# A fused attention and expert kernel: diagonal blocks streamed only to the diagonal, one head of each pair mirrored, and the first group's parts made in halves

## Chip, cores and metric

One core of one Trainium2 chip runs the kernel. The metric is the device time of one execution in microseconds; lower is better.

## What is computed

One transformer layer: differential attention, a layer norm, a mixture of experts with per-expert capacity, and another layer norm, on X of 2 x 1024 tokens of 128 features. Cut to what matters here:

```python
Q, K, V = proj(Wq), proj(Wk), proj(Wv)        # 2 batches, 16 heads, 1024 tokens, 16 features
Q1, Q2 = jnp.split(Q, 2, axis=-1)             # 8 features each: two score maps per head
K1, K2 = jnp.split(K, 2, axis=-1)
causal = jnp.tril(jnp.ones((n, n), bool))
A1 = jnp.where(causal, einsum('bhnd,bhmd->bhnm', Q1, K1) * scaling, -inf)
A2 = jnp.where(causal, einsum('bhnd,bhmd->bhnm', Q2, K2) * scaling, -inf)
attn = softmax(A1) - lam * softmax(A2)
O = einsum('bhnm,bhmd->bhnd', attn, V)        # then RMS norm, Wo, residual, layer norm
# then 8 experts (gelu, 128 -> 256 -> 128), each taking its 256 best tokens, residual, layer norm
```

## The kernel before

**Groups and maps.** The attention goes by 16 groups (G); a group is two heads of one batch, that is four score maps (MAPS, index c; c // 2 is the head). Q and K are split into three bfloat16 parts whose products are summed by stacking them on the contraction rows, 72 of them (ROWS), 74 with the two rows that carry the negated row maximum (SROWS). A matmul of this stage has 32 output partitions (COLS = 4 strips, here called lanes), so four of them, one per lane, fill a bank's 128 partitions.

**Streams.** TensorE runs an order that the function plan() writes out beforehand (PE_ORDER), merged from three streams. Stream a: max units (max_unit, line 1280), raw scores of one query tile of 128 rows against the keys up to it, in four banks (NRING); VectorE takes their row maxima (take_max: line 967 adds the causal mask and takes the maximum where a unit holds the diagonal, line 971 takes a plain maximum). After a group's last max unit VectorE negates and splits the maxima in two bfloat16 parts (lines 979, 983, 986), the shift unit turns them (line 1290), VectorE copies them out (line 993), and SyncE writes them as the two more rows of that group's Q (shift(g), line 658). Stream b: score units (score_unit, line 1302), keys on the partitions, in three banks; ScalarE takes exp of them into one of six slots (line 869). Stream p: products with V (products, line 1329, float32), whose four maps lie in the four lanes. When a group's half is summed, ScalarE copies it (line 846), TensorE transposes it (out_unit, line 1312), ScalarE copies it again (line 853), and GpSimd normalises it (lines 755, 768, 775).

**Diagonal.** A tile of 128 queries against the same 128 keys needs only its triangle. Before the change every block is streamed whole, all four lanes over the same columns; the maxima get the mask `causal` added on VectorE, and the exponentials are masked by one affine_select of GpSimd over all four maps (line 782), which the tile's products wait for (s_mask). Eight of a group's twelve score tiles (masked(j)) and eight of its max tiles hold a diagonal block. Where such a block is wider than 256 columns a unit is one map, else it is two or four.

**Planner.** plan() simulates the engines with fixed costs (w / 2.4 ns for a unit's columns, w / 0.96 for VectorE, 650 ns for a mask) and picks at each step the ready stream with the earliest due time. The four engines' orders come from it; at run time they meet by semaphores: s_afill, s_afree, s_bfill, s_bfree, s_mask and others, one increment per unit, by the unit's last matmul.

**The start.** The first group's q and k are projected first (line 1259, into one bank), split into three parts by ScalarE and VectorE in turn (hi, line 809; rest, line 934; mid, line 802; low, line 927), stored to DRAM by SyncE (line 634) and loaded again in the layout of the matmuls (lines 667 to 674). Meanwhile TensorE projects the other groups' q and k (line 1232) with fills between (keep_busy, line 1244), then takes up the first max units at line 1280 with one projection of Q and K or of V (line 1236) after every second. The last fill ahead of the first max unit has 512 columns. The parts of the others are stored by lines 641 and loaded by 651 and 652.

After the last group comes the expert part, lines 1416 and 1432 on TensorE, not touched by the change.

## Time and profile before

| | |
|---|---|
| runs | 592.6 us median of 3 (592.5 to 594.36) |
| profiled execution | 595.3 us, its span 593.6 us |
| TensorE busy | 577.2 us, 97% |
| VectorE busy | 513.4 us, 86% |
| ScalarE busy | 411.8 us, 69% |
| GpSimd busy | 157.6 us, 27% |

The attention is some 440 us of the span, the expert part the last 133 us. PE is TensorE's matmuls, PEld its weight loads, DVE VectorE, ACT ScalarE, POOL GpSimd, SP SyncE. Times of rows are in microseconds from the start of the span. Matmuls are pipelined: a row's duration is from its start until its results are written, so neighbours overlap, and the pace is read from one start to the next.

### The profile page before, as it was taken

To read this page: it belongs to the slowest core of one execution; us is meant where nothing else is said; L and a number is where in the kernel's file an instruction comes from. 1 tells how busy PE (TensorE), PEld (TensorE's weight loads), DVE (VectorE), ACT (ScalarE), POOL (GpSimd) and SP (SyncE) were. 2 spreads that over 40 slices of the span, in tenths; PEclk is the share of its full clock that TensorE was granted. 3 is DMA by queue.
4 is the path that set the end of the run, shared out by engine and by line. 5 is a ranking of instruction groups with operands and counts; after the bars stand their busy time and mean duration, and the time that the engine had idled before them with its cause. 6 is when DMAs were issued, how large, how long until landed. Compare 5 with 4: busy or idle time off the path is not lost.

```text
span 593.6 us, 22842 instructions
## 1 busy us (share of the span) xinstructions
PE 577.2 (97%) x9541; PEld 352.0 (59%) x9541; DVE 513.4 (86%) x1855; ACT 411.8 (69%) x816; POOL 157.6 (27%) x245
## 2 busy tenths in 40 slices
PE   9999999999999999999999999999899999999995
PEld 5333656565665556656556565656465464369994
DVE  4899999999999999999999999999968534779997
ACT  4864877978879788787978879788875757650000
POOL 4882041141431414323152231514413100000000
PEclk9999999999999999999999999999998999999998
DMA  5686720220202202021120211200000000000010
GB/s 155 182 272 199 221 84 20 67 70 17 83 13 74 63 24 84 4 83 50 38 83 5 83 38 49 83 4 4 3 2 3 0 1 0 2 0 2 19 37 19
DMA packets 18551, 33.24 MB, mean 56 GB/s; under 512 B 3712, under 2 KB 14592, under 8 KB 16288
## 3 DMA queue, kind: packets, MB, share of 16 engines
q1 hardware_dynamic: 18304, 31.65, 17.5%
q8 instruction: 75, 1.23, 0.9%
q14 instruction: 28, 0.23, 0.1%
q10 hardware_dynamic: 144, 0.13, 0.1%
HBM read 24.17 MB, written 7.34 MB: 53 GB/s over the span
## 4 chain that ended last, share of the span: by engine, by line
PE 78%; DVE 14%; DMA 3%; ACT 2%; issue 2%; POOL 0%; SPq 0%; DVEq 0%; ACTq 0%; POOLq 0%
PE bank L1302 20%; PE bank L1280 19%; PE bank L1329 19%; PE bank L1416 8%; DVE o_all L1207 6%; PE bank L1312 3%; PE bank L1232 3%; DMA arena<-mT 2%; DVE m_raw L971 2%; ACT arena L869 2%; DVE rest L967 1%; PE bank L1355 1%; PE bank L1432 1%; DVE o_all L1077 1%; DVE stats L1068 1%
## 5 line engine op out<-in xcount | busy, mean ns | idle before, releaser
L869 ACT ACTIVATE arena<-bank 128x512 f32<-128x512 f32 (+1 forms) x608 | 305.7, 588 | 64.5 <-PE bank L1302 62.8
L1280 PE MATMUL bank<-arena 72*32 72x512 bf16 (+3 forms) x3072 | 225.9, 326 | 0.0
L1302 PE MATMUL bank<-arena 74*32 74x512 bf16 (+3 forms) x3072 | 221.3, 327 | 2.6 <-DMA arena<-mT 1.2
L967 DVE CUSTOM_DVE_ANT_0 rest<-bank,causal 128x512 bf16<-128x512 f32 (+3 forms) x512 | 217.1, 482 | 4.2 <-PE bank L1280 3.4
L971 DVE TENSOR_REDUCE m_raw<-bank 128x1 f32<-128x512 f32 x256 | 164.6, 679 | 19.5 <-PE bank L1280 19.0
L1329 PE MATMUL bank<-arena 128*32 128x256 f32 (+2 forms) x2304 | 179.4, 381 | 1.6 <-POOL arena L782 1.3
L782 POOL TENSOR_SCALAR_AFFINE_SELECT arena<-arena 128x512 f32<-128x512 f32 x128 | 82.2, 648 | 285.0 <-ACT arena L869 284.7
L1302 PEld LDWEIGHTS bank<-arena 74*32 74x32 bf16 x3072 | 82.7, 95 | 67.4 <-ACT arena L869 23.8
L1280 PEld LDWEIGHTS bank<-arena 72*32 72x32 bf16 x3072 | 82.3, 96 | 58.4 <-issue 12.4
L1329 PEld LDWEIGHTS bank<-arena 128*32 128x32 f32 x2304 | 75.9, 110 | 37.8 <-issue 5.2
L1432 PE MATMUL bank<-w,arena 128*128 128x128 f32 x512 | 58.0, 276 | 1.8 <-DVE o_all L1207 1.8
L1416 PE MATMUL bank<-xT,w 128*128 128x512 f32 x128 | 58.4, 603 | 1.0 <-ACT arena L853 0.7
L1432 PEld LDWEIGHTS bank<-w,arena 128*128 128x128 f32 x512 | 57.6, 192 | 2.0 <-DVE o_all L1207 2.0
L899 ACT ACTIVATE arena<-bank 128x512 f32<-128x512 f32 x64 | 38.1, 598 | 22.3 <-PE bank L1416 22.2
L912 ACT ACTIVATE rstd<-rstd 128x4 f32<-128x4 f32 (+2 forms) x5 | 1.0, 204 | 59.7 <-DVE rstd L1073 59.7
L967 DVE DVE_READ_ACCUMULATOR2_ANT m_raw<- 128x1 f32 x512 | 41.4, 81 | 0.0
L1416 PEld LDWEIGHTS bank<-xT,w 128*128 128x128 f32 x128 | 22.9, 191 | 23.6 <-issue 20.6
L1207 DVE SCALAR_TENSOR_TENSOR o_all<-bank,gate,o_all 128x128 f32<-128x128 f32 x112 | 32.2, 345 | 3.6
L846 ACT ACTIVATE arena<-bank 128x512 f32<-128x512 f32 x32 | 19.6, 612 | 7.3 <-PE bank L1329 7.3
L853 ACT ACTIVATE arena<-bank 128x512 f32<-128x512 f32 x32 | 17.5, 595 | 6.8 <-PE bank L1312 6.8
L1312 PEld LDWEIGHTS bank<-ident,arena 128*128 128x128 f32 x128 | 14.3, 145 | 12.4 <-issue 12.4
L1312 PE MATMUL bank<-ident,arena 128*128 128x128 f32 x128 | 18.3, 289 | 0.0
(142 smaller groups left out, 354.2 us busy)
## 6 DMA issues: line engine op xcount, KB each, us to landing
arena<-parts SPq DMA_DIRECT2D x90, 192.0 KB
parts<-arena SPq DMA_DIRECT2D x12, 384.0 KB, 6.2
arena<-first SPq DMA_DIRECT2D x12, 96.0 KB
parts<-arena SPq DMA_DIRECT2D x4, 288.0 KB, 4.5
w<-in_W SPq DMA_DIRECT2D x1, 1024.0 KB, 5.8
out<-o_all SPq DMA_DIRECT2D x3, 256.0 KB, 2.3
xT<-in_XT SPq DMA_DIRECT2D x2, 256.0 KB, 4.0
xT<-in_XT SPq DMA_DIRECT2D x1, 512.0 KB, 3.6
```

Source lines behind the costliest of these rows:

```text
L782: nc.gpsimd.affine_select(out=probs[slot][:, :, 0:P], in_=probs[slot][:, :, 0:P], compare_op=ALU.is_ge, fill=0.0, base=0, pattern=[[0, MAP ...
L869: nc.scalar.activation(probs[tile % NSLOT][:, c0:c1, 0:z - a], ring_b[idx % NRING_B][:, 0:(c1 - c0) * (z - a)].rearrange("p (c n) -> p c n ...
L899: nc.scalar.activation(hT[e][:, f, n0:n0 + BANK], bank[5 + i % 3][:, :], ACT.Gelu).then_inc(s_gelu, 1)
L967: last = nc.vector.tensor_tensor_reduce(out=summed[:, slot, here], in0=src[:, here], in1=causal[:, BANK - w:BANK], scale=1.0, scalar=-3.0e ...
L971: return nc.vector.tensor_reduce(out=to[:, c0:c1], in_=src[:, 0:(c1 - c0) * w].rearrange("p (c k) -> p c k", k=w), axis=AX.X, op=ALU.max)
L1207: last = V.scalar_tensor_tensor(out=y[:, t, :], in0=bank[Y_BANKS[i % len(Y_BANKS)]][:, (t - t0) * D:(t - t0 + 1) * D], scalar=gate[:, t, e ...
L1280: last = nc.tensor.matmul(ring_a[idx % NRING][32 * j:32 * (j + 1), at:at + z - a], operand(q_op, first_q, g, ROWS, c, i * P + 32 * j, i * ...
L1302: last = nc.tensor.matmul(ring_b[idx % NRING_B][32 * j:32 * (j + 1), at:at + z - a], operand(k_op, first_k, g, SROWS, c, s * P + 32 * j, s ...
L1312: last = nc.tensor.transpose(ring_b[idx % NRING_B][:, t * P:(t + 1) * P], oT[:, half * BANK + t * P:half * BANK + (t + 1) * P], ident[:, :])
L1329: last = nc.tensor.matmul(pv[32 * c:32 * c + 32, a - half * BANK:z - half * BANK], v_grp[:, g % NBUF, c // 2, s, :], probs[tile % NSLOT][: ...
L1416: nc.tensor.matmul(bank[5 + i % 3][:, :], w1[:, e, f * P:(f + 1) * P], xT[:, n0:n0 + BANK], start=True, stop=True).then_inc(s_hid, 1)
L1432: last = nc.tensor.matmul(dst[:, (t - t0) * D:(t - t0 + 1) * D], hT[e][:, f, t * P:(t + 1) * P], w2[:, e, f, :], start=f == 0, stop=f == 1)
```

## The change

- Every block that holds a diagonal is streamed only as far as a lane needs it: lane j of 128 rows needs 32, 64, 96 or 128 columns of the last 128. In maps 2 and 3, the second head (mirrored(c)), the four strips of 32 rows lie in reverse order on the partitions, so that the lane that has the long part in one map has the short one in the next. The maps are taken in the order 0, 2, 1, 3 (MAP_ORDER, taken), and in_turn issues a unit's matmuls with the lane first that has had the fewest columns.
- What goes with a mirrored head is mirrored too: a second mask (causal2), a second unit matrix for the shift (identb2, so the shift unit has four matmuls that sum into two lanes' outputs), the values on the partitions (the V projection is now eight matmuls of 32 rows, in four lanes), and the mask of the exponentials. GpSimd selects over maps 0 and 1 only and multiplies maps 2 and 3, as integers, by a 0/1 table (keep). plan() gets the shorter columns and 1000 ns for a mask.
- Scores of a mirrored or shortened block leave old numbers in the bank's unused columns. They are masked afterwards; where a bank has held the sums of an out unit (sums_in), the first score unit over it is streamed whole.
- Since lanes end at different times, every unit's last matmul of each lane increments the semaphore, four per unit.
- The first group's q and k are projected, split and waited for in two halves of 256 columns in two banks; the last fill ahead of the first max unit has 128 columns instead of 512. Three small loads are added: causal2 on ScalarE's queue at the start, identb2 and keep on SyncE's queue after the first group's loads.

```diff
+MAP_ORDER = (0, 2, 1, 3)
+def taken(c0, c1):
+    if c1 - c0 == MAPS:
+        return slice(0, MAPS), [(c, c) for c in MAP_ORDER]
+    if c1 - c0 == 2:
+        return slice(c0 // 2, MAPS, 2), [(c0 // 2 + 2 * k, k) for k in range(2)]
+    return slice(MAP_ORDER[c0], MAP_ORDER[c0] + 1), [(MAP_ORDER[c0], 0)]
+def mirrored(c):
+    return c // 2 == 1
...
             w = width(what)
-            now += w / 2.4 + matmul
+            now += (w - (48 * (what[3] - what[2]) if holds_diagonal(what) else 0)) / 2.4 + matmul
             before_vector(max(dve, now + fill))
...
                 if masked(j):
-                    pool = max(pool, act + 250) + 650
+                    pool = max(pool, act + 250) + 1000
                     mask_done[t] = pool + 50
...
         m_neg = sb("m_neg", [P, MAPS * NT])
-        m_parts = sb("m_parts", [P, 2, MAPS * NT], BF16)
+        m_parts = sb("m_parts", [P, 2, 3 * MAPS * NT], BF16)
+        m_half = MAPS * NT // 2
+        def m_part(r):
+            return m_parts[:, r, :].rearrange("p (h z) -> p h z", z=3 * m_half)[:, :, 0:m_half]
...
                 sp.dma_start(*first_k_rows(1, r)).then_inc(s_half[1], 16)
+            sp.dma_start(identb2[:, :].bitcast(I32), c_ident2).then_inc(s_mirror, 16)
+            sp.dma_start(keep, c_keep).then_inc(s_mirror, 16)
             for m, v in enumerate((lq1, lk1, lq2, lk2)):
             for u in range(N_EARLY_QK):
-                sp.wait_ge(s_lo, u + 2)
+                sp.wait_ge(s_lo, u + 3)
                 store(u)
...
+            first_mask = True
             for kind, g, what in POOL_ORDER:
                     waited(s_bfree, B_THROUGH[g, what])
-                    nc.gpsimd.affine_select(out=probs[slot][:, :, 0:P], in_=probs[slot][:, :, 0:P], compare_op=ALU.is_ge,
-                                            fill=0.0, base=0, pattern=[[0, MAPS], [1, P]],
-                                            channel_multiplier=-1).then_inc(s_mask, 1)
+                    nc.gpsimd.affine_select(out=probs[slot][:, 0:2, 0:P], in_=probs[slot][:, 0:2, 0:P], compare_op=ALU.is_ge,
+                                            fill=0.0, base=0, pattern=[[0, 2], [1, P]], channel_multiplier=-1)
+                    if first_mask:
+                        pool.wait_ge(s_mirror, 32)
+                        first_mask = False
+                    nc.gpsimd.tensor_tensor(out=probs[slot][:, 2:4, 0:P].bitcast(I32), in0=probs[slot][:, 2:4, 0:P].bitcast(I32),
+                                            in1=keep.unsqueeze(1).broadcast_to([P, 2, P]), op=ALU.mult).then_inc(s_mask, 1)
                 elif kind == "values":
...
             def mid(k):
+                act.wait_ge(s_rest, k + 2)
+                nc.scalar.activation(early(k)[0][:, 1, :], rest[:, k % 2, :], ACT.Copy).then_inc(s_mid, 1)
+            act.wait_ge(s_gproj, 1)
+            for c in HALVES:
+                nc.scalar.activation(group_sb[:, 0, c], group_half(c), ACT.Copy).then_inc(s_hi, 1)
+            for k, c in enumerate(HALVES):
                 act.wait_ge(s_rest, k + 1)
-                nc.scalar.activation(early(k)[0][:, 1, :], rest[:, k % 2, :], ACT.Copy).then_inc(s_mid, 1)
-            for k in range(1 + N_EARLY_QK):
-                if k:
-                    act.wait_ge(s_proj, k)
-                else:
-                    act.wait_ge(s_gproj, 1)
+                nc.scalar.activation(group_sb[:, 1, c], rest[:, 0, c], ACT.Copy).then_inc(s_mid, 1)
+            for k in range(1, 1 + N_EARLY_QK):
+                act.wait_ge(s_proj, k)
                 nc.scalar.activation(early(k)[0][:, 0, :], early(k)[1][:, :], ACT.Copy).then_inc(s_hi, 1)
-                if k >= 1:
+                if k >= 2:
                     mid(k - 1)
...
             def low(k):
-                dve.wait_ge(s_mid, k + 1)
+                dve.wait_ge(s_mid, k + 2)
                 nc.vector.tensor_tensor(out=early(k)[0][:, 2, :], in0=rest[:, k % 2, :], in1=early(k)[0][:, 1, :],
-            for k in range(1 + N_EARLY_QK):
+            for k, c in enumerate(HALVES):
                 dve.wait_ge(s_hi, k + 1)
+                nc.vector.tensor_tensor(out=rest[:, 0, c], in0=group_half(c), in1=group_sb[:, 0, c], op=ALU.subtract).then_inc(s_rest, 1)
+            for k, c in enumerate(HALVES):
+                dve.wait_ge(s_mid, k + 1)
+                nc.vector.tensor_tensor(out=group_sb[:, 2, c], in0=rest[:, 0, c], in1=group_sb[:, 1, c], op=ALU.subtract).then_inc(s_lo, 1)
+            for k in range(1, 1 + N_EARLY_QK):
+                dve.wait_ge(s_hi, k + 2)
                 if k >= 2:
-                    dve.wait_ge(s_lo, k - 1)
+                    dve.wait_ge(s_lo, k)
                 nc.vector.tensor_tensor(out=rest[:, k % 2, :], in0=early(k)[1][:, :], in1=early(k)[0][:, 0, :],
                                         op=ALU.subtract).then_inc(s_rest, 1)
-                if k >= 1:
+                if k >= 2:
                     low(k - 1)
...
             dve.wait_ge(s_const, 3)
+            dve.wait_ge(s_causal2, 16)
                 to = m_raw[:, g % 2, :, i, n] if g else first_m[:, i // 4, :, i % 4, n]
+                these, places = taken(c0, c1)
                 if holds_diagonal(unit):
-                    for c in range(c0, c1):
-                        here = slice((c - c0) * w, (c - c0 + 1) * w)
+                    for c, k in places:
+                        here = slice(k * w, (k + 1) * w)
                         last = nc.vector.tensor_tensor_reduce(out=summed[:, slot, here], in0=src[:, here],
-                                                              in1=causal[:, BANK - w:BANK], scale=1.0, scalar=-3.0e38,
-                                                              op0=ALU.add, op1=ALU.max, accum_out=to[:, c:c + 1])
+                                                              in1=(causal2 if mirrored(c) else causal)[:, BANK - w:BANK], scale=1.0,
+                                                              scalar=-3.0e38, op0=ALU.add, op1=ALU.max, accum_out=to[:, c:c + 1])
                     return last
-                return nc.vector.tensor_reduce(out=to[:, c0:c1], in_=src[:, 0:(c1 - c0) * w].rearrange("p (c k) -> p c k", k=w),
+                return nc.vector.tensor_reduce(out=to[:, these], in_=src[:, 0:(c1 - c0) * w].rearrange("p (c k) -> p c k", k=w),
                                                axis=AX.X, op=ALU.max)
...
                     t = i - N_QK
-                    nc.tensor.matmul(dst[:, 0:2 * DH * H], xT[:, t * P:(t + 1) * P], wv[:, :],
-                                     start=True, stop=True).then_inc(s_vproj, 1)
+                    heads_of = wv[:, :].rearrange("p (g h d) -> p g h d", g=GB, h=2)
+                    for h in range(2):
+                        for j in range(COLS):
+                            b = t * P + 32 * (COLS - 1 - j if h else j)
+                            at = dst[32 * j:32 * (j + 1), h * DH * H:(h + 1) * DH * H].rearrange("p (g d) -> p g d", g=GB)
+                            last = nc.tensor.matmul(at, xT[:, b:b + 32], heads_of[:, :, h, :], start=True, stop=True)
+                    last.then_inc(s_vproj, 1)
                 nc.tensor.matmul(bank[0][:, 0:P], ones[:, :], ones[:, :], start=True, stop=True)
-            def keep_busy(cols, dst=bank[0]):
-                nc.tensor.matmul(dst[:, 0:cols], wq[:, 0:P], xT[:, 0:cols], start=True, stop=True)
+            def keep_busy(cols, dst=bank[0], at=0):
+                nc.tensor.matmul(dst[:, at:at + cols], wq[:, 0:P], xT[:, 0:cols], start=True, stop=True)
...
                         pe.wait_ge(s_xrest, 16)
-                    last = nc.tensor.matmul(bank[1][64 * j + 32 * h:64 * j + 32 * (h + 1), :], w[:, 0:MAPS * DH],
-                                            xT[:, h * BANK:(h + 1) * BANK], start=True, stop=True)
+                    for c in HALVES:
+                        last = nc.tensor.matmul(group_half(c)[64 * j + 32 * h:64 * j + 32 * (h + 1), :], w[:, 0:MAPS * DH],
+                                                xT[:, h * BANK + c.start:h * BANK + c.stop], start=True, stop=True)
             last.then_inc(s_gproj, 1)
             for i in range(PROJ_BANKS, PROJ_FIRST - 1):
-                keep_busy(PIECE)
+                keep_busy(PIECE, bank[2 + i // 2 % 2], i % 2 * PIECE)
                 projection(i)
             pe.wait_ge(s_x2, 16 * 2)
-            keep_busy(PIECE)
+            keep_busy(PIECE, bank[1], PIECE)
             projection(PROJ_FIRST - 1)
-            keep_busy(BANK)
+            keep_busy(P, bank[0], BANK - P)
+            lanes = [0] * COLS
+            sums_in = [[[False] * BANK for j in range(COLS)] for k in range(NRING_B)]
+            def in_turn(columns):
+                at = 0
+                for j in sorted(range(COLS), key=lambda j: (lanes[j], columns[j])):
+                    at = max(at, lanes[j])
+                    lanes[j] = at + columns[j]
+                    yield j
                     pe.wait_ge(s_afree, idx - NRING + 1)
-                for c in range(c0, c1):
-                    at = (c - c0) * (z - a)
-                    for j in range(COLS):
-                        last = nc.tensor.matmul(ring_a[idx % NRING][32 * j:32 * (j + 1), at:at + z - a],
-                                                operand(q_op, first_q, g, ROWS, c, i * P + 32 * j, i * P + 32 * (j + 1)),
-                                                operand(k_op, first_k, g, ROWS, c, a, z), start=True, stop=True)
-                last.then_inc(s_afill, 1)
+                places = taken(c0, c1)[1]
+                for c, k in places:
+                    rows = [COLS - 1 - j if mirrored(c) else j for j in range(COLS)]
+                    cols = [z - a - (P - 32 * (b + 1) if holds_diagonal(unit) else 0) for b in rows]
+                    for j in in_turn(cols):
+                        q0, at = i * P + 32 * rows[j], k * (z - a)
+                        last = nc.tensor.matmul(ring_a[idx % NRING][32 * j:32 * (j + 1), at:at + cols[j]],
+                                                operand(q_op, first_q, g, ROWS, c, q0, q0 + 32),
+                                                operand(k_op, first_k, g, ROWS, c, a, a + cols[j]), start=True, stop=True)
+                        if (c, k) == places[-1]:
+                            last.then_inc(s_afill, 1)
                 pe.wait_ge(s_afree, idx - NRING + 1)
-                for r in range(2):
-                    last = nc.tensor.matmul(ring_a[idx % NRING][MAPS * NT * r:MAPS * NT * (r + 1), 0:P], m_parts[:, r, :], identb[:, :],
-                                            start=True, stop=True)
-                last.then_inc(s_afill, 1)
+                if g == 0:
+                    pe.wait_ge(s_mirror, 32)
+                for h, unit_matrix in enumerate((identb, identb2)):
+                    for r in range(2):
+                        last = nc.tensor.matmul(ring_a[idx % NRING][MAPS * NT * r:MAPS * NT * (r + 1), 0:P],
+                                                m_parts[:, r, MAPS * NT * h:MAPS * NT * (h + 1)], unit_matrix[:, :],
+                                                start=h == 0, stop=h == 1)
+                        last.then_inc(s_afill, 1)
                     pe.wait_ge(s_bfree, idx - NRING_B + 1)
-                for c in range(c0, c1):
-                    at = (c - c0) * (z - a)
-                    for j in range(COLS):
-                        last = nc.tensor.matmul(ring_b[idx % NRING_B][32 * j:32 * (j + 1), at:at + z - a],
-                                                operand(k_op, first_k, g, SROWS, c, s * P + 32 * j, s * P + 32 * (j + 1)),
-                                                operand(q_op, first_q, g, SROWS, c, a, z), start=True, stop=True)
-                last.then_inc(s_bfill, 1)
+                places = taken(c0, c1)[1]
+                for c, k in places:
+                    rows = [COLS - 1 - j if mirrored(c) else j for j in range(COLS)]
+                    at = k * (z - a)
+                    skip = [32 * b if a == P * s else 0 for b in rows]
+                    skip = [0 if any(sums_in[idx % NRING_B][j][at:at + skip[j]]) else skip[j] for j in range(COLS)]
+                    for j in in_turn([z - a - x for x in skip]):
+                        k0 = s * P + 32 * rows[j]
+                        sums_in[idx % NRING_B][j][at + skip[j]:at + z - a] = [False] * (z - a - skip[j])
+                        last = nc.tensor.matmul(ring_b[idx % NRING_B][32 * j:32 * (j + 1), at + skip[j]:at + z - a],
+                                                operand(k_op, first_k, g, SROWS, c, k0, k0 + 32),
+                                                operand(q_op, first_q, g, SROWS, c, a + skip[j], z), start=True, stop=True)
+                        if (c, k) == places[-1]:
+                            last.then_inc(s_bfill, 1)
...
                                                oT[:, half * BANK + t * P:half * BANK + (t + 1) * P], ident[:, :])
-                last.then_inc(s_bfill, 1)
+                    last.then_inc(s_bfill, 1)
+                lanes[:] = [0] * COLS
+                sums_in[idx % NRING_B] = [[True] * BANK for j in range(COLS)]
```

## Rows read from the trace of the kernel before

**Rows 1.** The profile page: busy time of the matmuls.

```profile
PE 577.2 (97%) x9541; PEld 352.0 (59%) x9541; DVE 513.4 (86%) x1855; ACT 411.8 (69%) x816; POOL 157.6 (27%) x245
```

**Rows 2.** Busy time by stretch: us, engines (instructions), granted clock, DMA share, GB/s.

```profile
52.00:102.40 50.40, 50.26 (x1068) 29.92 (x1072) 49.72 (x179) 40.49 (x82) 13.05 (x22) 1.00 0.40 113
102.40:402.00 299.60, 298.21 (x6422) 178.74 (x6416) 282.35 (x1018) 249.64 (x504) 90.72 (x153) 1.00 0.17 51
402.00:420.70 18.70, 18.70 (x405) 10.75 (x398) 17.39 (x68) 15.62 (x32) 4.91 (x9) 1.00 0.02 4
420.70:460.10 39.40, 36.86 (x566) 22.01 (x558) 30.66 (x76) 27.43 (x58) 14.22 (x20) 0.96 0.01 3
```

**Rows 3.** The same view, one period (PE, PEld, DVE, ACT, POOL).

```profile
127.38:152.36 24.98, 24.98 (x544) 15.02 (x538) 23.67 (x88) 20.82 (x42) 7.75 (x14) 1.00 0.17 51
```

**Rows 4.** VectorE's waits, 102.4 to 427: us in total, times, longest.

```profile
DVE m_raw L971 <- PE bank L1280: 17.6, 14, 1.6
```

**Rows 5.** Timeline of TensorE from 130.3: start, us, line, tiles, shape, count.

```profile
130.43 0.40 PE L1280 MATMUL bank<-arena 72*32 72x128 bf16 x16
130.65 0.40 PE L1302 MATMUL bank<-arena 74*32 74x256 bf16 x8
```

**Rows 6.** Matmuls of single lines in 96.90:96.93 (first two) and 96.95:97.00: ns min/median/max.

```profile
L1302 PE MATMUL bank<-arena x2: 326/326/326, 96.9 to 96.9; 74*32 74x384 bf16 x2
L1290 PE MATMUL bank<-identb,m_parts x2: 219/219/219, 96.9 to 96.9; 128*32 128x128 bf16 x2
...
L1302 PE MATMUL bank<-arena x4: 326/326/326, 96.9 to 97.0; 74*32 74x384 bf16 x4
```

**Rows 7.** Groups by form: count | busy us, mean ns of one | idle before.

```profile
L1280 PE MATMUL bank<-arena 72*32 72x128 bf16 x512 | 12.7, 218 | 0.0
```

**Rows 8.** Timeline of all engines, 107 to 112, around one group's transposes.

```profile
107.46 1.07 PE L1329 MATMUL bank<-arena 128*32 128x512 f32 x8
...
108.46 1.09 PE L1312 MATMUL bank<-ident,arena 128*128 128x128 f32 x8
...
109.48 0.40 PE L1302 MATMUL bank<-arena 74*32 74x512 bf16 x4
...
110.15 0.69 DVE L971 TENSOR_REDUCE m_raw<-bank 128x1 f32<-128x512 f32 x1 [1.26 <-PE bank L1280]
```

**Rows 9.** TensorE's waits, 420.7 to 460.1.

```profile
PEld bank L1302 <- ACT arena L869: 5.0, 16, 0.4
```

**Rows 10.** Timeline of the start; the last row is the first scores.

```profile
10.69 1.53 SPq L667 DMA_DIRECT2D arena<-first  x2
...
12.26 2.05 SPq L670 DMA_DIRECT2D arena<-first  x3
...
18.09 0.61 PE L1280 MATMUL bank<-arena 72*32 72x512 bf16 x8
...
52.00 0.62 PE L1302 MATMUL bank<-arena 74*32 74x512 bf16 x8 [0.71 <-DMA arena<-mT]
```

**Rows 11.** Waits of SyncE's queue, 0 to 60.

```profile
SPq L658 <- DVE m_raw L971: 0.9, 1, 0.9
```

**Rows 12.** The chain that ended last, 0 to 60: start, us, what.

```profile
1.26 4.21 DMA wq<-in_WqT
...
10.85 0.43 PE bank L1244 x2
...
17.30 0.86 PE bank L1244 x2
...
20.30 0.63 PE bank L1236 x2
```

**Rows 13.** Groups by form of GpSimd.

```profile
L782 POOL TENSOR_SCALAR_AFFINE_SELECT arena<-arena 128x512 f32<-128x512 f32 x128 | 82.2, 648 | 285.0 <-ACT arena L869 284.7
...
L755 POOL TENSOR_TENSOR arena<-arena,rinv 128x512 f32<-128x512 f32 x16 | 16.9, 1055 | 4.4 <-DVE rinv L998 4.4
...
L775 POOL TENSOR_TENSOR o_all<-arena,o_two 128x256 f32<-128x256 f32 x16 | 11.7, 733 | 0.4 <-POOL o_two L768 0.4
```

45 lines of the change are left out of this document (31 added, 14 removed).

## Prediction

> **What bounds the kernel now.** I read the page's busy shares, then the stretches of each engine by stage, then one period of the steady state, then who waits for whom. TensorE is busy 97% of the span [rows 1]. By stage [rows 2]: from 102.4 to 402 us, where the sixteen groups follow each other, TensorE is busy 298.21 of 299.60 us and VectorE 282.35; between 52 and 102.4 VectorE is busy 49.72 of 50.40 us, so both are full; from 420.7 to 460.1 there are no maxima left and neither is full. One period, from one group's transposes out to the next one's, is 24.98 us: TensorE 24.98 busy, VectorE 23.67, ScalarE 20.82, GpSimd 7.75 [rows 3]. So TensorE bounds the period, and VectorE lies only 1.31 us under it. Nearly all of that slack is one stall: between 102.4 and 427 us VectorE waits 14 times for the max matmuls, 17.6 us together [rows 4], 1.26 us each. The whole gain of the change has to fit into that stall.
>
> **The diagonal blocks on TensorE.** The work is paid by columns: sixteen matmuls of 128 columns take the 0.22 us from 130.43 to 130.65 [rows 5], that is four lanes (the four strips of 32 output partitions) side by side, four matmuls each, 55 ns per matmul, or 2.3 columns per ns. (2.4 columns per ns is the upper of the clock's two levels, and the granted clock is 1.00 in this stretch [rows 3].) After the change a diagonal block's lanes stream 32, 64, 96 and 128 columns instead of 128 each. One head is mirrored, so over an ordinary and a mirrored map each lane saves 96 columns, 48 per map. A group has 8 diagonal blocks of maxima and 8 of scores, with 4 maps each: 64 x 48 = 3072 columns per lane, at 2.4 per ns 1.28 us per period.
>
> This needs lanes that run on their own, each starting its next matmul while others still stream. The trace has one place with unequal lanes: the shift unit uses two of four. Between 96.90 and 96.93 us two matmuls of line 1290 start and, of the next score unit, two of four; the other two start after 96.95 [rows 6]. So free lanes go ahead, even ahead of the program's order, and the busy ones follow. I take the lanes as independent.
>
> What could stay of the saving? The trace's shortest tiled matmul has 128 columns [rows 5, 7]; of 32 columns it shows none. Bounds: from 13 ns (pure streaming) up to 55 ns, the start to start of 128 columns. At the upper bound the four units per period whose blocks are 128 wide save nothing (4 x 4 x 48 columns, 0.32 us) and 0.96 us are left. I take 1.20, nearer to streaming, as the matmuls in the other six of eight blocks stay above 128 columns.
>
> The Trainium skill ("TensorE: Matmul & The Clock Gate", Part 1) says that starts never lie closer than about 25 ns. For the queue as a whole the trace disagrees: 16 starts in 0.22 us. If it held inside a lane, an estimate from that page is 12 ns more for each 32-column matmul, 0.09 us per period, which is inside my bounds.
>
> Extra work there: the shift unit has four matmuls of 128 columns instead of two, 0.05 us per period. The first scores after the transposes must still be streamed whole where a bank holds old sums, but in the order written for the steady state these are tile 4 and 5, which have no diagonal: nothing. TensorE's period becomes 24.98 - 1.20 + 0.05 = 23.83 (23.75 to 24.07).
>
> **VectorE beside it.** Its maxima still read whole blocks, so it needs the same 23.67 us. Now two engines are within 0.2 us of each other, coupled by four max banks. The stall of 1.26 us arises as TensorE does a product of 1.00 us and transposes of 1.02 us in a row (from 107.46 and from 108.46), and VectorE, having emptied its banks, waits until 110.15 [rows 8]. With a faster TensorE the banks are fuller when this burst begins, so the stall should shrink nearly to nothing; but any wait that remains, on either side, adds directly. I put 0.2 us per period for it: 24.03 us, a gain of 0.95. Twelve periods lie between 102.4 and 402: 11.4 us (bounds: 12 x 1.23 = 14.8 with no wait left; 12 x 0.4 = 4.8 if two thirds of the stall stay).
>
> **Outside these periods.** From 52 to 102.4 VectorE idles 0.68 us [rows 2]; I take 0.4. From 402 to 420.7 it idles 1.31 us [rows 2]; 0.9. From 420.7 to 460.1 the remaining diagonal scores, 48 maps by the written order, are worth 48 x 48 / 2.4 = 0.96 us, but TensorE waits 5.0 us for ScalarE's exponentials there [rows 9], so 0.4. The feed-forward part after 460.1 isn't touched: 0.
>
> **The start.** The fill ahead of the first max unit shrinks from 512 to 128 columns: from 0.86 us, just ahead of the first max matmul at 18.09 [rows 10, 12], to a quarter, 0.64 us less. The halves (256 columns, two pieces pipelined over ScalarE and VectorE) finish the three parts sooner, but SyncE is then the next thing: the q rows occupy its queue from 10.69 to 12.22, and the k rows go at 12.26 behind them [rows 10]. So the halves bring about nothing; I count 0.5 us for the first max unit. The value projections now keep the four-lane shape: 0.63 us for 256 columns against 0.43 for a fill of as many in the full shape [rows 12] says that 0.2 us of reshaping goes with each, on TensorE, while VectorE is close to full. Then all meets the first scores at 52.00, which wait for the shift's DMA [rows 10]; SyncE waits only 0.9 us for VectorE ahead of it [rows 11], the rest is its own queue of stores. The two new DMAs on SyncE (mirrored identity, keep mask) stand in that queue ahead of the lambda vectors and all stores, and one more on ScalarE's queue: at 0.68 us per issue (three in 2.05 us [rows 10]) 1.4 us at most, part of which the stores' later waits take up. Of up to 0.9 us gained I keep 0.5 (bounds -0.5 and 0.9).
>
> **GpSimd.** A mask of 648 ns [rows 13] becomes a select over half the maps (0.32 to 0.65 us) and an integer product of 256 elements. No integer product of this kind is in the trace; the nearest is a 256-element add of 733 ns, the other side a 512-element product with broadcast of 1055 ns [rows 13]. I take 0.75, so about 1.1 us per mask, 0.45 more, 3.6 us per period on an engine that is busy 7.75 of 24.98. Its cover is that idle time, and the products run a quarter of a group behind the scores. Cost: 0. VectorE's added memset and ScalarE's early DMA lie in the first 5.5 us, where the chain waits for the weights' DMA [rows 12].
>
> **Semaphores.** Each unit now increments four times instead of once. No row prices that. Bounds: 0, and one 128-column matmul (55 ns) of delay to the consumer per unit. Only where a consumer starves does it count, once per period: 0.05 us, inside the 0.2 above.
>
> **Sum.** 11.4 + 0.4 + 0.9 + 0.4 + 0.5 = 13.6 us. The profiled execution took 595.3 us, of which 593.6 are its span; its result would be 581.7. The median of the runs is 592.6, 2.7 lower; the same 13.6 off gives 579.0.
>
> **Rivals.** (1) VectorE takes TensorE's place early: the stall after the transposes stays for the most part, because the order is fixed and VectorE (23.67) is as slow as TensorE. Gain 0.2 to 0.6 per period, 12 of them plus about 1: 3.5 to 8 us, 584.5 to 589. For it: both engines are already full from 52 to 102.4. Against: the stall has a clear cause that fuller banks mend. 20%. (2) The change doesn't do what it says: lanes of unequal length fall back into step, so that each set of four waits for its longest. Then TensorE keeps 24.98 and only the start moves: 592. Rows 6 speak against it. 6%. (3) Slower, by GpSimd: without masks it needs 7.75 - 8 x 0.65 = 2.6 us per period, so it becomes the bound when a mask costs over (24.0 - 2.6) / 8 = 2.7 us, a product over some 2.3 us. At 3 us for the product a period is 2.6 + 8 x 3.35 = 29.4 and the kernel 16 x 4.4 = 70 us slower, 663 us. The rows say a third of that, but integer multiplication isn't in them. 5%. (4) Slower, by increments: if TensorE stood still for the three extra increments of each of the 76 units of a period, 16 ns each would cost 76 x 3 x 0.016 = 3.6 us and turn 1.2 of gain into 2.4 of loss per period, some 36 us more: 629. From 5 ns each on it eats the gain. Nothing in the trace speaks for it: an increment sits on the last matmul of every unit and the next starts on time [rows 5]. 5%.
>
> On (4), the Trainium skill ("TensorE: Matmul & The Clock Gate", Part 3, the cost of per-tile semaphores) says that increments at a tile's completion serialize, with a tail of about 26 ns each. By that page, as an estimate, the tail is 79 ns longer per unit; read as a delay of the consumer it costs 0.08 us per period, about 1 us in all, and the sum would be 12.5; read as time of TensorE it is rival 4, at its own figure far above 629. No run here shows which.
>
> **Chances.** Forecast (574 to 584.5) 62%, rival 1 20%, rival 2 6%, rivals 3 and 4 10%, the rest, 2%, beyond 574. The full bounds, 14.8 + 0.7 + 1.3 + 1.0 + 0.9 = 18.7, give 573.9. The range runs from 573.5 to 588. A measurement of this kernel tells about 0.3%, 1.8 us, from no change: faster 0.83, the same 0.08, slower 0.09.
>
> **What would show it.** Right: periods between transposes near 24.0 us; VectorE's one stall of 1.26 us mostly gone, with VectorE over 98% busy; a 128-wide unit of 16 matmuls near 0.15 us where it took 0.22; the masks' two instructions near 1.1 us with no new wait of the products on GpSimd; first max unit near 17.6 and first scores still after 51 us. Wrong: TensorE's period at 24.98, or many small waits of VectorE for TensorE and back; a product on GpSimd over 2 us.

## The result, and the profile after

The changed kernel takes 599.8 us (median of 4 runs, 598.4 to 601.1), the kernel before beside it 593.5 us (592.5 to 595.8): ratio 1.009, 95% interval 1.0054 to 1.0125. It is slower by 0.9%, where 579.0 was predicted. The profiled execution took 598.4 us, its span 596.7, against 595.3 and 593.6 before; the profiles differ by 3.1 us, less than the medians. Medians below are over all runs of a kernel and ratios over its fast ones; one run each of e9 (its profiled one), e15, e17 and e18 was in a second, slower state.

What was meant to shrink did shrink. The page's line of busy times and the timeline of TensorE around a 128-wide unit of maxima (start, us, line, tiles, shape, count):

```profile
PE 569.4 (95%) x9805; PEld 369.9 (62%) x9805; DVE 513.7 (86%) x1858; ACT 410.7 (69%) x818; POOL 219.9 (37%) x373
```
```profile
264.02 0.33 PE L1356 MATMUL bank<-arena 72*32 72x64 bf16 x16
264.19 0.40 PE L1389 MATMUL bank<-arena 74*32 74x512 bf16 x4
```

The sixteen matmuls take 0.17 us where they took 0.22 [rows 5]. Columns of all matmuls of a period (those of float32 counted twice), divided by 2.4 per ns and shared over the four lanes, give 23.92 us of streaming before and 22.79 after: 1.13 us less, where 1.20 was forecast. But the period did not follow. Busy time by stretch, with the same columns as [rows 2]:

```profile
52.00:102.40 50.40, 49.33 (x1010) 30.51 (x1013) 46.23 (x169) 39.92 (x80) 17.43 (x33) 0.93 0.39 113
102.40:402.00 299.60, 294.65 (x6476) 189.76 (x6472) 284.24 (x1021) 248.35 (x505) 137.62 (x252) 1.00 0.17 51
422.10:463.10 41.00, 35.71 (x570) 21.70 (x560) 29.89 (x74) 27.71 (x58) 19.71 (x29) 1.00 0.01 2
```
```profile
260.20:285.20 25.00, 24.57 (x544) 15.84 (x540) 23.64 (x87) 20.71 (x42) 11.50 (x22) 1.00 0.17 50
```

One period is 25.00 us (24.98 before [rows 3]), and now neither TensorE (24.57) nor VectorE (23.64) is full. GpSimd went from 7.75 to 11.50. Waits between 102.4 and 427 us (us in total, times, longest):

```profile
PEld bank L1389 <- ACT arena L915: 40.0, 138, 0.5
...
DVE m_raw L1026 <- PE bank L1356: 13.7, 13, 1.1
ACT arena L899 <- PE bank L1400: 13.7, 12, 1.1
...
PE bank L1419 <- POOL arena L825: 4.8, 12, 0.4
...
DVE rest L1022 <- PE bank L1356: 2.5, 12, 0.2
```

VectorE's stall, 1.26 us each in [rows 4], is still 1.06 + 0.21. And there is a new kind: twelve times, once a period, a product waits for the masks' integer product on GpSimd. The timeline just ahead of one group's transposes shows it:

```profile
280.75 2.45 ACT L915 ACTIVATE arena<-bank 128x512 f32<-128x512 f32 x5 [2.44 <-PE bank L1389]
...
282.98 0.41 POOL L820 TENSOR_SCALAR_AFFINE_SELECT arena<-arena 128x256 f32<-128x256 f32 x1 [2.86 <-ACT arena L915]
...
283.35 0.73 POOL L825 TENSOR_TENSOR arena<-arena,cmp 128x256 int32<-128x256 int32 x1
...
284.19 0.19 PEld L1419 LDWEIGHTS bank<-arena 128*32 128x32 f32 x8 [0.83 <-issue]
284.23 0.64 PE L1419 MATMUL bank<-arena 128*32 128x512 f32 x4 [0.42 <-POOL arena L825]
```

ScalarE starves for 2.44 us: TensorE's order now has four products' pieces with maxima ahead of the next group's first scores; five exponentials follow, then the two mask instructions until 284.08, then the product that must come before the transposes. In the written order of the kernel before, 17 units lie between the last scores of tile 0 and its product; in the kernel after, 10. That order is not in the diff as such: the planner writes it from the costs that the diff changes (shorter diagonal units, a longer mask).

The first transposes of a group start at these times (us), and what follows the last maxima:

| | first group | third | 14th | 15th | 16th | end of span |
|---|---|---|---|---|---|---|
| before | 78.2 | 133.4 | 410.1 | 432.5 | 457.5 | 593.6 |
| after | 81.5 | 135.1 | 410.5 | 433.6 | 461.0 | 596.7 |

So the profiled 3.1 us are +3.3 before the first transposes, -2.9 from there to the 14th, +3.0 in the last two groups, -0.4 behind. The start, TensorE's timeline:

```profile
48.35 0.41 PE L1356 MATMUL bank<-arena 72*32 72x512 bf16 x4
48.56 0.41 PE L1309 MATMUL bank<-identb 128*32 128x512 bf16 x4
51.94 0.57 PE L1389 MATMUL bank<-arena 74*32 74x416 bf16 x8 [2.97 <-DMA arena<-mT]
```

The maxima of the first groups are through sooner, and TensorE has nothing left for 2.97 us (0.71 in [rows 10]) while the shift's DMA, no earlier than before, is awaited: first scores 51.94 against 52.00. Then the granted clock falls to its lower level (1.2 of 2.4 GHz), here the stretch from 54.1 to 61.0; in the kernel before, the same stretch read 1.00. (A shorter one, 3.4 us from 40.5, comes before the pause, with no pause above 0.69 us ahead of it.)

```profile
50.00:54.00 4.00, 1.90 (x32) 0.77 (x32) 1.60 (x5) 1.50 (x4) 0.00 (x0) 1.00 0.54 178
54.10:61.00 6.90, 6.90 (x105) 3.54 (x107) 4.71 (x13) 3.87 (x9) 4.69 (x9) 0.51 0.48 135
```

In the tail (422.1 to 463.1) TensorE waits for masks 4.1 us in the weight loads and 2.8 in the matmuls; from 420.7 to 460.1 before it was 2.7 and 1.3:

```profile
PEld bank L1389 <- ACT arena L915: 6.0, 18, 0.6
...
PEld bank L1419 <- POOL arena L825: 4.1, 4, 2.2
...
PE bank L1419 <- POOL arena L825: 2.8, 3, 1.9
```

### The profile page after: what moved, and what is told of

Its sections match the earlier page's. It is cut to its first block, busy times and chain, and to the rows that moved or that the text cites. A ratio compares the mean times of both kernels' runs of the same rounds, so it can differ in the third digit from the quotient of the medians.

```text
span 596.7 us, 23506 instructions
## 1 busy us (share of the span) xinstructions
PE 569.4 (95%) x9805; PEld 369.9 (62%) x9805; DVE 513.7 (86%) x1858; ACT 410.7 (69%) x818; POOL 219.9 (37%) x373
## 3 DMA queue, kind: packets, MB, share of 16 engines
q8 instruction: 77, 1.26, 0.9%
## 4 chain that ended last, share of the span: by engine, by line
PE 69%; DVE 12%; ACT 8%; POOL 7%; issue 2%; DMA 2%; DVEq 0%; SPq 0%; POOLq 0%; ACTq 0%
PE bank L1419 20%; PE bank L1389 18%; PE bank L1356 15%; PE bank L1506 8%; ACT arena L915 6%; DVE o_all L1262 6%; PE bank L1400 2%; POOL o_all L774 2%; POOL arena L825 2%; POOL arena L769 2%; PE bank L1445 1%; POOL arena L820 1%; PE bank L1522 1%; DMA arena<-mT 1%; DVE o_all L1132 1%
## 5 line engine op out<-in xcount | busy, mean ns | idle before, releaser
L1356 PE MATMUL bank<-arena 72*32 72x512 bf16 (+15 forms) x3072 | 224.2, 316 | 1.6 <-DVE m_raw L1026 0.7
L1389 PE MATMUL bank<-arena 74*32 74x512 bf16 (+15 forms) x3072 | 220.1, 318 | 4.4 <-DMA arena<-mT 3.0
L1389 PEld LDWEIGHTS bank<-arena 74*32 74x32 bf16 x3072 | 91.0, 95 | 83.3 <-ACT arena L915 50.2
L820 POOL TENSOR_SCALAR_AFFINE_SELECT arena<-arena 128x256 f32<-128x256 f32 x128 | 54.5, 425 | 231.8 <-ACT arena L915 231.5
L1356 PEld LDWEIGHTS bank<-arena 72*32 72x32 bf16 x3072 | 94.1, 97 | 34.8 <-DVE m_raw L1026 5.3
L1419 PEld LDWEIGHTS bank<-arena 128*32 128x32 f32 x2304 | 80.6, 110 | 34.3 <-issue 14.0
L825 POOL TENSOR_TENSOR arena<-arena,cmp 128x256 int32<-128x256 int32 x128 | 93.8, 733 | 0.0
```

The costliest lines, as they stand in the source:

```text
L820: nc.gpsimd.affine_select(out=probs[slot][:, 0:2, 0:P], in_=probs[slot][:, 0:2, 0:P], compare_op=ALU.is_ge, fill=0.0, base=0, pattern=[[0, ...
L825: nc.gpsimd.tensor_tensor(out=probs[slot][:, 2:4, 0:P].bitcast(I32), in0=probs[slot][:, 2:4, 0:P].bitcast(I32), in1=keep.unsqueeze(1).broa ...
L1356: last = nc.tensor.matmul(ring_a[idx % NRING][32 * j:32 * (j + 1), at:at + cols[j]], operand(q_op, first_q, g, ROWS, c, q0, q0 + 32), oper ...
L1389: last = nc.tensor.matmul(ring_b[idx % NRING_B][32 * j:32 * (j + 1), at + skip[j]:at + z - a], operand(k_op, first_k, g, SROWS, c, k0, k0 ...
L1419: last = nc.tensor.matmul(pv[32 * c:32 * c + 32, a - half * BANK:z - half * BANK], v_grp[:, g % NBUF, c // 2, s, :], probs[tile % NSLOT][: ...
```

## The experiments

Each kernel is compared with the kernel before in the same session. "Order" means TensorE's written order. Periods are from one group's first transposes to the next one's, and are steady to 0.02 us except for single longer ones.

### The order and the mask's length

**e1_old_order**: the kernel after, with the planner's costs as they were. TensorE's written order is then unit for unit that of the kernel before.

```diff
-            now += (w - (48 * (what[3] - what[2]) if holds_diagonal(what) else 0)) / 2.4 + matmul
+            now += w / 2.4 + matmul
-            now += (w - (48 * (what[2] - what[1]) if masked(j) else 0)) / 2.4 + matmul
+            now += w / 2.4 + matmul
-                    pool = max(pool, act + 250) + 1000
+                    pool = max(pool, act + 250) + 650
```

> The changed kernel, its planner given back the full columns and 650 ns for a mask, so that the four engines work in nearly the order of before; every matmul, mask and load is as changed. Order theory (the new order puts the next group's first scores so late that ScalarE starves 2.4 us in each period and the product ahead of the transposes then waits for it): the period falls from 25.0 to 24.0 to 24.4 us, and the kernel to 583 to 590 us. Mask theory (the mask of 1.1 us instead of 0.65 holds up the product wherever it stands): the period stays at 25.0 or above. VectorE theory (two engines equally long cannot overlap better): stays at 24.9 or above.

Measured: 599.1 us, ratio 1.0098 (1.0069 to 1.0126). Period 24.81: below 25.0, but far from the 24.0 to 24.4 of the order theory.

**e2_short_mask**: the kernel after, integer product over 8 of a block's 128 columns (maps 2 and 3 are masked only there).

```diff
-  in0=probs[slot][:, 2:4, 0:P].bitcast(I32), in1=keep.unsqueeze(1).broadcast_to([P, 2, P])
+  in0=probs[slot][:, 2:4, 0:8].bitcast(I32), in1=keep[:, 0:8].unsqueeze(1).broadcast_to([P, 2, 8])
```

> The changed kernel in its own order, but the integer product of each mask covers 8 of 128 columns, so maps 2 and 3 are masked only in those (that part of the computation is left out); a mask then lasts about 0.55 us in place of 1.1. Mask theory: the product ahead of the transposes starts some 0.6 us sooner and the period is 24.4 us, the kernel about 590. Order theory: the same chain ScalarE, GpSimd, product gets shorter too, 24.4 to 24.6; both differ from the VectorE theory, by which it stays at 25.0.

Measured: 593.8 us, ratio 0.9993 (0.9967 to 1.0019). Period 24.56; the instruction fell from 733 to 230 ns:

```profile
L825 POOL TENSOR_TENSOR arena<-arena,cmp 128x16 int32<-128x16 int32 x128 | 29.4, 230 | 0.0
```

**e12_old_order_short_mask**: both edits.

> The changed kernel in the planner's old order with the integer product over 8 of 128 columns (maps 2 and 3 are masked only there): the shorter streaming without its dearer mask. The last two periods, which have no maxima to fill TensorE (22.5 and 25.0 us before, 23.7 and 26.5 in this order with the long mask), come back to about 47.5 us together if the mask's length causes their loss, and stay at 50 if the changed streaming does. The period in the middle stays at 24.8, as no product waits for a mask there. The kernel about 595.

Measured: 598.3 us, ratio 1.0064 (1.0027 to 1.0101). Period 24.81; last two groups 22.44 + 25.05 us, as before (22.47 + 24.96), where after has 23.04 + 27.43 and e1 23.72 + 26.54. (e2, in the new order, has 23.25 + 27.31.)

**e4_before_long_mask**: the kernel before with a mask of the same two instructions (select on maps 0 and 1, a product by ones on maps 2 and 3, which stay unmasked).

```diff
-  nc.gpsimd.affine_select(out=probs[slot][:, :, 0:P], ...).then_inc(s_mask, 1)
+  nc.gpsimd.affine_select(out=probs[slot][:, 0:2, 0:P], ...)
+  nc.gpsimd.tensor_tensor(out=probs[slot][:, 2:4, 0:P].bitcast(I32), ..., op=ALU.mult).then_inc(s_mask, 1)
```

> The kernel before in its own order, its mask made as long as the changed one: a select over maps 0 and 1 and an integer product over maps 2 and 3, by a table of ones, so maps 2 and 3 stay unmasked (that part is left out). Mask theory: the period grows from 24.97 to 25.3 or more. Order theory: in this order the first scores stand some 25 units ahead of their product, the longer mask is hidden, 24.97 within 0.1 and the kernel within 2 us of before (the end of the attention, where no maxima fill the time, may lose 1 us).

Measured: 597.7 us, ratio 1.0081 (1.0051 to 1.011). Middle periods 24.95, unchanged; last two groups 23.72 + 27.95, 4.2 us more. TensorE's waits from 420 to 463 us:

```profile
PEld bank L1332 <- POOL arena L786: 7.1, 6, 2.0
...
PE bank L1332 <- POOL arena L786: 5.4, 7, 1.7
```

What follows from the four: in the written order of before the longer mask costs nothing in the middle and 2.8 us (e1 over e12) to 4.2 us (e4) in the last two groups, where no maxima cover it. Of e4's 4.2 up to 1.7 belongs to a stretch of 3.4 us at the lower clock, from 437.7. In the new order the longer mask costs 0.44 us in each middle period as well (25.00 against 24.56), but in the last two groups the short mask brings nothing there: 50.56 us in e2, 50.47 in after. A stretch of 3.4 us at the lower clock, from 423.1, hides up to 1.7 in e2, so that in this order at least 1.4 of the 3.0 us lost in the last two groups is not the mask's. And the old order alone does not bring the gain either: 24.81 instead of 24.03. There another cause binds, one that masks don't touch.

### What binds the middle periods

The old order has one stall of VectorE per period. Timeline of e1 around one group's transposes:

```profile
235.05 1.87 DVE L1026 TENSOR_REDUCE m_raw<-bank 128x1 f32<-128x512 f32 x3
235.13 0.39 PE L1356 MATMUL bank<-arena 72*32 72x512 bf16 x4
...
235.44 1.07 PE L1419 MATMUL bank<-arena 128*32 128x512 f32 x8
...
236.44 1.09 PE L1400 MATMUL bank<-ident,arena 128*128 128x128 f32 x8
...
237.69 0.39 PE L1356 MATMUL bank<-arena 72*32 72x512 bf16 x4
...
238.21 0.69 DVE L1026 TENSOR_REDUCE m_raw<-bank 128x1 f32<-128x512 f32 x1 [1.29 <-PE bank L1356]
```

At 235.05 VectorE turns to the last three units that the order places ahead of the burst (product and transposes); the third starts on TensorE at 235.13. They are 1.87 us of work, and the next unit reaches VectorE 3.16 us after 235.05. The difference is the stall, 1.29 us. It was the same in the kernel before; the rows of its timeline just ahead of [rows 8]:

```profile
105.58 0.68 DVE L971 TENSOR_REDUCE m_raw<-bank 128x1 f32<-128x512 f32 x1
...
107.02 1.88 DVE L971 TENSOR_REDUCE m_raw<-bank 128x1 f32<-128x512 f32 x3
...
107.23 0.39 PE L1280 MATMUL bank<-arena 72*32 72x512 bf16 x4
```

3.13 us from 107.02 to 110.15, less 1.88: 1.25. The banks were not full. The unit at 107.23 goes into the bank of the unit four ahead of it, which VectorE had read by 106.26 (first row), 0.97 us earlier, and the bank of the masked unit read just before 107.02 stays empty through the burst. In e1 the same distance is 0.85 us. So there was room for a faster TensorE to run ahead, and it did not. Counting units against the written order shows where: the last unit that starts as soon as its bank comes free (within 0.12 us) is the ninth unit of maxima ahead of the burst, and from its start to the start of the first unit behind the transposes it is 7.65 us before (252.31 to 259.96) and 7.66 in e1 (254.84 to 262.50), although shorter blocks save 1008 columns per lane there, 0.42 us at 2.4 per ns. In that stretch TensorE's scores wait for ScalarE, in e1 five times in a period:

```profile
PEld bank L1389 <- ACT arena L915: 1.3, 5, 0.4
```

(before: 1.1 us in four times). That ScalarE's exponentials hold this stretch is read from these waits, and no run tests it. All of e1's 0.17 us comes from the rest of the period, 17.33 us before and 17.15 in e1, in which VectorE reads without a break once the first unit behind the transposes has come. Two cuts, each of 0.53 us a period, tell which engine sets the pace of that rest.

**e13_less_vector**: e1 with less for VectorE to read (part of the maxima left out).

```diff
+ read = w // 2 if g and MAX_ITEMS[g].index(unit) in (1, 2) else w
-  in_=src[...].rearrange("p (c k) -> p c k", k=w)
+  in_=src[...].rearrange("p (c k) -> p c k", k=w)[:, :, 0:read]
```

> The kernel of the old order (59.. us run: middle periods 24.81 us, VectorE busy 23.4, one stall of 1.3 us after the transposes) with VectorE's load cut: of each group's second and third item (512 columns, no diagonal) only the first 256 columns are reduced, so 2 x 256 columns at 0.96 a ns = 0.53 us a period are left out of the row maxima; they lie ten us away from the transposes. Theory V (VectorE's own work plus its stall behind the product and the transposes set the period, and TensorE's idle time is waiting for VectorE's banks): the middle periods fall from 24.81 by the whole 0.53 to about 24.3. Rival T (TensorE's queue with its breaks sets it): they stay at 24.8, and VectorE's idle time grows by 0.5 us.

**e14_less_tensor**: e1 with less for TensorE to stream (part of the products behind the maxima left out).

```diff
+ if g and MAX_ITEMS[g].index(unit) in (0, 1, 2, 3, 8):
+     cols = [n // 2 for n in cols]
```

> The kernel of the old order with TensorE's load cut by the same 0.53 us a period: of five of each group's items (512 columns, no diagonal) only 256 columns per lane are streamed, 5 x 107 ns; VectorE still reads all 512 columns of the bank, old values in half of them. Theory V: the middle periods stay within 0.1 us of 24.81 and TensorE's idle time grows by 0.5 us. Rival T: they fall to about 24.3. A mixture (both engines wait for each other inside a period): each of the two cuts gives part of its 0.5 us, in places that the waits show.

**e16_before_less_vector**: the kernel before with VectorE's cut.

> The kernel before with the same cut of VectorE's load (256 columns less in two items of each group, 0.53 us a period left out of the row maxima). If TensorE sets the period of the kernel before, as the prediction read it, its middle periods stay at 24.97 and VectorE's idle time grows from 1.3 to about 1.8 us. If VectorE with its stall already set it there, they fall to about 24.5, and the prediction's first step was wrong.

One period each of e1, e13, e14 and e16 (columns as in [rows 3]):

```profile
211.63:236.44 24.81, 24.67 (x544) 15.28 (x541) 23.42 (x86) 20.90 (x43) 11.46 (x22) 1.00 0.17 49
```
```profile
208.74:233.08 24.34, 24.34 (x544) 16.29 (x541) 23.05 (x86) 20.90 (x43) 11.48 (x22) 1.00 0.17 52
```
```profile
212.80:237.62 24.82, 24.39 (x545) 14.99 (x541) 23.43 (x86) 20.77 (x43) 11.48 (x22) 1.00 0.17 50
```
```profile
208.51:233.47 24.96, 24.96 (x542) 14.69 (x538) 23.44 (x86) 20.86 (x43) 7.76 (x14) 1.00 0.17 51
```

VectorE's cut shortens e1's period by 0.47 us, TensorE's by nothing (the units that it cuts are the 16th to 24th units of maxima ahead of the transposes, and the time went into waits for VectorE's banks, 21.1 us of weight loads between 102.4 and 402 where e1 has 13.5; a cut inside the 7.65 us was not run), and VectorE idles on in both (24.34 - 23.05 = 1.29 us in e13, 1.39 in e14). In the kernel before VectorE's cut moves the period by 0.02: there TensorE bound, as the prediction read it. So TensorE's saving was usable only down to 24.81, VectorE's 23.42 plus 1.39 idle: 0.17 of the 1.25 us that this order's streams are shorter.

In the kernel after, in its new order, the banks do get fuller: the last unit ahead of the burst starts 0.21 us after its bank came free. With the short mask (e2) VectorE's stall is then 0.65 + 0.25 us and the period 24.56. With the long one the product of the burst waits 0.42 us for its mask, and the stall is 1.06 + 0.21 again. Whole runs: e13 593.7 us, ratio 0.9995 (0.9964 to 1.0025); e14 599.9, 1.0119 (1.0075 to 1.0163); e16 592.3, 0.9976 (0.996 to 0.9992).

### Taking the stall away

First one unit of maxima was moved from behind a group's transposes to ahead of them, in three kernels; then the reciprocal too, two units later on VectorE.

```diff
+for g in range(G - 2):
+    k = PE_ORDER.index(("out", g, 0))
+    m = next(m for m in range(k, len(PE_ORDER)) if PE_ORDER[m][0] == "max")
+    PE_ORDER.insert(k, PE_ORDER.pop(m))
```

> The changed kernel, with the max unit that follows each group's transposes issued just ahead of them, behind the product. Bank theory (VectorE, with 23.6 us of work, is the bound, since four banks hold less than the stretch without a max unit; its stall after the transposes is set by that stretch, not by TensorE's speed): VectorE's stall shrinks from 1.1 to about 0.5 us and the period from 25.0 to 24.4, the kernel to about 593. If TensorE's own waits for ScalarE's exponentials and the mask set the period, it stays at 25.0.

> The same move in the changed kernel with the planner's old costs (period 24.81 there, VectorE 23.5 busy and one stall of 1.4 us, no wait of a product for a mask). Bank theory: stall 0.6 us, period 24.1 to 24.3, the kernel 7 us faster than without the move, about 592. Otherwise 24.8.

> The same move in the kernel before. There TensorE is busy for the whole of each period of 24.97 us, by full columns, so although VectorE's stall may change its shape, the period stays at 24.97 within 0.05 and the kernel within 1 us of before. If instead the banks had bounded that kernel too, it would fall to 24.4 and the kernel by 7 us.

> The changed kernel in the planner's old order, with a max unit ahead of the transposes as in the run before, and now VectorE's reciprocal two maxima later, so that it no longer takes over the stall (it had waited 1.0 us per period for the transposes' copies). Bank theory: VectorE's stalls fall from 1.3 to about 0.4 us, the period from 24.81 (25.02 with the first move alone) to 24.0 to 24.3 us. If TensorE or a ring of ScalarE and GpSimd sets the pace, the period stays at 24.8 or above.

> The same two moves in the changed kernel's own order. There TensorE also waits for ScalarE (3.2 us per period in short pieces) and for the mask of the product ahead of the transposes. Bank theory alone: 24.2 to 24.4. Bank theory with the mask chain as a second bound: 24.8 to 25.0, VectorE's waits spread over other places.

> The same two moves in the kernel before, as a control. TensorE streams full columns there for the whole period: it stays at 25.0 to 25.2 (25.18 with the first move alone, one change of shape more), although VectorE's stall goes. If VectorE's stall had bounded the kernel before, it would fall to 24.4.

| kernel | us | ratio (95%) | period |
|---|---|---|---|
| e6 after, unit moved | 602.5 | 1.0159 (1.0115 to 1.0204) | 25.22 |
| e7 old order, unit moved | 603.6 | 1.0181 (1.013 to 1.0232) | 25.02 |
| e8 before, unit moved | 596.7 | 1.006 (1.0035 to 1.0086) | 25.18 |
| e9 old order, both moved | 605.2 | 1.0174 (1.0111 to 1.0236) | 25.23 |
| e10 after, both moved | 601.6 | 1.0122 (1.0077 to 1.0167) | 25.22 |
| e11 before, both moved | 597.4 | 1.0053 (1.0024 to 1.0082) | 25.16 |

None is faster, and only e11's period came out as expected. With the unit moved, VectorE's reciprocal waited for the transposes' copies on ScalarE (e7: 12.1 us in 12 times); with the reciprocal moved too, the wait for maxima came back, since the moved unit left a gap at its old place. These six tell only that a stall moves if the units behind it stay where they are.

**e15_all_one_earlier**: e1 with all units from the transposes on one place earlier, so that no gap arises, and the reciprocal one unit later on VectorE.

```diff
+    at = [m for m in range(k, len(PE_ORDER)) if PE_ORDER[m][0] == "max"]
+    last = next(m for m in range(8, len(at)) if at[m] == at[m - 1] + 1)
+    held = [PE_ORDER[m] for m in at[:last + 1]]
+    for m, unit in zip(at, held[1:]):
+        PE_ORDER[m] = unit
+    PE_ORDER.pop(at[last])
+    PE_ORDER.insert(k, held[0])
+    k = DVE_ORDER.index(("invert", g, None))
+    m = next(m for m in range(k, len(DVE_ORDER)) if DVE_ORDER[m][0] == "max")
+    DVE_ORDER.insert(m, DVE_ORDER.pop(k))
```

> The kernel of the old order in which every unit of row maxima from the transposes on stands one place earlier: one goes between the product ahead of the transposes and the transposes themselves, the following ones each take the place of the one before, until where two stood side by side one place is given up; the reciprocal stands one unit later on VectorE. Nothing is left out and no gap arises at an old place. If VectorE's stall of 1.3 us behind the transposes is due to the distance between two units of maxima (product 0.85 and transposes with their change of shape more than the four banks hold), the stall falls to under 0.5 us and the middle periods from 24.81 to 24.2 or less. Rival: the stall only moves (the reciprocal waits for the transposes' copies, or TensorE waits for a bank ahead of the transposes), and the period stays at 24.8 to 25.0.

Measured: 597.9 us, ratio 1.006 (1.0022 to 1.0097); one period, and the stall in it:

```profile
210.38:234.91 24.53, 24.53 (x544) 16.48 (x540) 23.61 (x86) 20.90 (x43) 11.49 (x22) 1.00 0.18 51
```
```profile
236.65 0.42 DVE L1034 CUSTOM_DVE_ANT_0 rest<-bank,causal 128x256 bf16<-128x256 f32 x1 [0.87 <-PE bank L1368]
```

The stall fell from 1.29 to 0.87 us and the period by 0.28, two thirds of it, and less than expected. That makes the distance between two units of maxima across the burst the cause of at least this part; the reciprocal's move was made with it and not run alone. It is the shortest period of any kernel here that computes everything.

**e18_between_transposes**: e15 with a unit between the two halves of the transposes too, and with the fill below.

```diff
+for g, half in [(g, half) for g in range(G - 2) for half in range(2)]:
+    k = PE_ORDER.index(("out", g, half))
...
```

> The same with fill, and in addition a unit of maxima between the two halves of the transposes, the following ones again one place earlier. VectorE binds (the cut of its load alone gave 0.47 of 0.53 us a period) and waits 0.9 us a period behind the transposes in the kernel with one place earlier; TensorE has 0.5 us or more to spare. Theory: the wait falls by 0.5 us or more and the middle periods from 24.54 to about 24.1, 6 us in all, so that this kernel is faster than before (about 0.992). Rival: the transposes change the shape of TensorE's work twice more (0.8 us issue ahead of them, 0.17 behind, twice a group), TensorE takes the bound back, and the middle periods stay at 24.5 or rise.

Measured: 597.5 us, ratio 1.0069 (1.0038 to 1.01). Expected gain not found; one period, and VectorE's waits from 102.4 to 402:

```profile
211.34:235.99 24.65, 24.65 (x544) 16.27 (x541) 23.98 (x86) 21.08 (x43) 11.46 (x22) 1.00 0.18 54
```
```profile
DVE rest L1034 <- PE bank L1368: 7.9, 27, 0.6
```

The waits fell from 11.4 us in e15 to 7.9 over the same stretch, but VectorE's busy time rose by 0.37 us a period, and the period by 0.12. Why the busy time rose was not looked into further; a maximum read alone takes 0.69 us and three in a row 1.87, so that busy time, too, depends on how steadily banks come.

### The start

**e5_fill**: the kernel after with twelve fills of four lanes ahead of the first scores.

```diff
                         pe.wait_ge(s_vcopy, TT)
+                        for _ in range(12):
+                            keep_shape()
```

> The changed kernel with twelve more fills (each 512 columns in four lanes, 2.6 us together) ahead of the first score unit, where TensorE otherwise stands still for 2.97 us while the shift's DMA lands. Clock theory: the pause made the granted clock fall to half from 54 to 61 us, which costs some 3 us; with fills it stays at 1.00 there, the first group's transposes come at 78 to 79 us instead of 81.5, and the kernel is 2 to 4 us faster than the changed one. Without that theory the first scores still start at 51.9 and nothing moves.

Measured: 599.0 us, ratio 1.0089 (1.0056 to 1.0122). First transposes 78.9 instead of 81.5, and the clock full until 112. Then TensorE paused again,

```profile
109.83 0.40 PE L1356 MATMUL bank<-arena 72*32 72x512 bf16 x4
...
111.75 0.36 PE L1356 MATMUL bank<-arena 72*32 72x160 bf16 x8 [1.52 <-DVE m_raw L1026]
```

the clock fell for 3.4 us, and the third transposes came at 135.6 (135.1 without the fill): the gain was given back. The pause, 1.52 us, and half of 3.4 us make up the 3.1 us by which this group is longer than without the fill (30.93 against 27.82).

**e17_earlier_and_fill**: e15 with the fill.

> The kernel with every unit of maxima one place earlier (middle periods 24.54, first transposes 81.3, 597.9) with twelve fills of TensorE ahead of the first scores added, as in the kernel with the fill alone, where the first transposes came at 78.9 with the clock full but the period behind the next transposes was late again. If the start's lateness comes from the halved clock alone and stays a gain in this order, the run is 2.4 us shorter than the kernel without the fill and within 0.3% of the kernel before. If it is given back as with the fill alone (VectorE's work in the second period, not the scores' start, sets when the second transposes come), it stays at 1.006 of before.

Measured: 596.3 us, ratio 1.0038 (1.001 to 1.0066), the best of the complete variants, still not faster than before. First transposes 78.9 (e15: 81.3), 14th 406.3 (e15: 408.3; before: 410.1), so here the 2.4 us stayed, all but 0.4. First hidden layer 458.5 (before: 460.2). The profiled run is one of two, of nine, at a mean granted clock of 0.997; the others lie between 0.976 and 0.991.

Two other traces belong here. e18 has the same fill, its pause is 1.34 us (e17: 1.39), and its clock fell all the same, from 53.8 for 6.8 us; its first transposes come at 81.4, as without a fill. And e11, whose start is that of the kernel before, had a pause of 0.94 us (0.71 before), the clock fell in it as in the kernel after, and its first transposes come at 81.6 instead of 78.2. The same stretch before and in e11:

```profile
54.10:61.00 6.90, 6.86 (x160) 3.45 (x160) 6.87 (x23) 5.93 (x14) 2.83 (x5) 1.00 0.42 109
```
```profile
54.10:61.00 6.90, 6.90 (x96) 3.14 (x92) 4.59 (x13) 4.35 (x9) 2.89 (x5) 0.51 0.71 171
```

So the late first transposes are the halved clock's, whatever the kernel. What goes ahead of it varies: of eleven traces with the changed start and no fill all have such a stretch (after pauses of 2.25 to 4.84 us), of six with the start of before one has it, of three with the fill one.

### The increments

**e3_before_four_incs**: the kernel before with each unit's increment on all four lanes.

```diff
-                last.then_inc(s_afill, 1)
+                        if c == c1 - 1:
+                            last.then_inc(s_afill, 1)
...
-                    dve.wait_ge(s_afill, idx + 1)
+                    dve.wait_ge(s_afill, COLS * (idx + 1))
```

> The kernel before, with four increments per unit of scores, maxima and transposes (each lane's last matmul) and waits for four times the count; nothing else differs. Increment theory: TensorE stands still or consumers start later, the period grows by 0.3 us or more, the kernel by 5 us or more. Order and mask theories: it stays at 24.97 within 0.05, the kernel within 1 us of before.

Measured: 595.9 us, ratio 1.0053 (1.0034 to 1.0071), at the full clock up to the span's last microseconds. That is neither the 0.3 us a period of the one theory nor the 0.05 of the others. One period:

```profile
210.05:235.16 25.11, 25.11 (x543) 15.86 (x539) 23.66 (x86) 20.99 (x43) 7.73 (x14) 1.00 0.16 47
```

0.13 us a period more than [rows 3]: 76 units with three more increments each come to 0.6 ns per increment. Whether TensorE itself takes longer or its consumers start later isn't separated; 0.11 of it lies in the stretch in which TensorE waits for ScalarE (7.76 us for 7.65). The Trainium skill ("TensorE: Matmul & The Clock Gate", Part 3, the cost of per-tile semaphores) gives a tail of 26.3 ns for each increment. As a delay to the consumer that is not excluded; as time of TensorE the trace has less than a fortieth of it.

## Why the prediction was wrong

**Right.** TensorE bounded the kernel before (e16). The lanes run on their own, and the streamed time fell by 1.13 us a period (1.20 forecast, inside 0.96 to 1.28). The mask takes 0.43 + 0.73 = 1.16 us (1.1). The first max unit starts at 17.53 (17.6), and the halves moved nothing at the first scores: 51.94 against 52.00. No cost behind 460 us.

**The step that failed first: "With a faster TensorE the banks are fuller when this burst begins, so the stall should shrink nearly to nothing".** It counted 0.2 us for waits. In the order of before (e1) the banks got no fuller: the unit ahead of the burst started 0.97 us after its bank came free before and 0.85 in e1, and the 7.65 us from the last unit that starts at once into a bank coming free to the first unit behind the transposes stayed 7.66, though 0.42 us of streaming was gone from them. The order gives VectorE three units there, 1.87 us, against a burst of 3.16 us as it sees it. In the new order the banks got fuller (0.21 us), and the longer mask lengthened the burst: 1.06 us of stall stayed. VectorE's period was thus 24.81, not 23.67, and of the 0.95 us a period that was forecast 0.17 were to be had (e1), 2 us for twelve instead of 11.4. This is rival 1's mechanism, which had 20%. e13 shows that VectorE sets the pace, with e14 for the part of the period that it cuts; why the stall stays is read from the traces. Its price, 0.2 to 0.6 a period, was about right at the lower end; its time, 584.5, was wrong through the next steps.

**"Cost: 0" for the longer mask.** The cover named (products a quarter of a group behind) is right for middle periods in the old order: e4, 24.95. It is missing in the last two groups, where e1 against e12 gives 2.8 and e4 against before 4.2 us (up to 1.7 of it the clock's), in the old order; in the new one e2 leaves the mask at most 1.6 of 3.0 us. The row that said so was there: TensorE's weight loads already waited 2.7 us for masks in the tail before.

**The order taken as fixed.** The prediction read it off the kernel before ("in the order written for the steady state these are tile 4 and 5") and called it fixed in rival 1. The diff changes three costs in the planner. The new order puts tile 2, a diagonal one, behind the transposes (streamed whole), and the product of tile 0 close behind its mask: 24.98 less 0.17 (shorter streams, e1), less 0.25 (the new order with the short mask, e2 against e12), plus 0.44 (the longer mask, after against e2) is 25.00.

**"I count 0.5 us" for the start.** Measured: -3.3 us. The forecast asked when the first scores come, and that was right; it didn't ask what TensorE does meanwhile. After 2.97 us of pause the clock fell to 1.2 GHz for 6.9 us, which at half the pace is some 3.4 us. With the pause filled and the clock full the first transposes come 2.6 (e5) and 2.4 us (e17) earlier; e5 has nothing left of it at the third transposes, and in e18 the fill did not keep the clock. e11 shows the same lateness in the code of before, so the change made the fall likely (eleven traces of eleven against one of six) and is not its only way. The Trainium skill ("TensorE: Matmul & The Clock Gate", Part 1, on the gate's oscillation in real kernels) tells of a kernel that waits for DMAs with TensorE idle and then starts again at half clock; in this trace the wait is for a DMA too, but TensorE started again at the full clock (1.00 from 50 to 54) and fell 2.2 us later, to 0.51.

**Increments: 0.05 us a period "inside the 0.2".** 0.13 where TensorE binds (e3), 2.1 us over sixteen groups, of the 3 us by which that kernel was slower by its ratio. How much of it remains where VectorE binds wasn't measured.

**Sum.** By marks of the profiled pair: +3.3 start, -2.9 middle, +3.0 last two groups, -0.4 behind. Of the middle's 2.9, 1.7 us lie before the third transposes, and 1.2 behind them, where the regular periods are equal and before had longer single ones (25.38, 25.43, 26.04). The medians stand 6.3 us apart and the ratio says 5.3; which stretches carry the rest isn't settled. The clock may: the runs of the kernel after had mean granted clocks of 0.983 to 0.989 and those of the kernel before, in the experiments' sessions, 0.990 to 0.998, most of them 0.995 or more. As an estimate, (1 - clock) times the span is lost where TensorE binds: 7 to 10 us after and mostly 1 to 3 before, a difference as large as that of the medians. Which other stretches these were, no profile shows.

**Open.** What holds the 7.65 us around the burst, what decides whether the clock falls after a pause of about a microsecond, VectorE's remaining 0.87 us of stall, and why a unit between the transposes makes VectorE busier, are not explained. What the new order would give with a mask as short as before's and a fill at the start wasn't run with the full masking.

## To carry to other kernels

Before counting a gain on the engine that binds, work out the next engine's period with its stalls in it, and ask of each stall which of its terms the change touches: here a burst on TensorE against the units that the written order leaves to VectorE, neither of which changed. Whether banks are full is counted, not assumed: compare the start of each unit with the end of the read that freed its bank. When a plan is made by costs, a diff of costs is a diff of the whole order; print both orders and look at what now stands next to what. And when a cut makes an engine wait longer for the same DMA, look at the clock behind that wait, and in more than one profile.

## What was not expected of the hardware

- Four increments per unit instead of one: 0.13 us in 76 units, 0.6 ns each.
- Lanes with 32, 64, 96 and 128 columns need no common start: sixteen such matmuls in 0.17 us, against 0.13 us of streaming (4 maps x 80 columns on average / 2.4).
- On GpSimd an integer product of 128x256 takes 733 ns, the same as its float add of 256 elements [rows 13], and 230 ns for 16 elements.
- A pause of 2.97 us on TensorE, after a stretch of maxima and fills, was followed by 6.9 us at 1.2 GHz; at the same place one of 0.71 us (before) wasn't, one of 0.94 (e11) was, one of 1.34 (e18) was and one of 1.39 (e17) wasn't.
